# Five stages of a graph network as one program, with the passes of neighbouring stages interleaved

## The diff under test

The five stages become one program. Each stage now gives a function `step(j, par, n)` for each engine, that is one slot of one pass. In the last three passes of a stage (j = 15, 16, 17) every slot is followed by the same slot of the next stage's passes -1, 0 and 1. There is one block, no wait for all stores between two stages, and no clearing between them: two sets of semaphores take turns, and a set is cleared in pass 3 of the following stage. Every place where a stage could overwrite what the one before still uses gets a wait on that stage's counter (`after`).

```diff
-def pipeline(nc, eng, quads, iteration, start=2):
-
-    for j in range(-1, start):
-        iteration(j, j % 2)
-    with nc.Fori(start, quads - 3, 2, engines=[eng.engine], hint_back_edge=True) as j:
-        iteration(j, 0)
-        iteration(j + 1, 1)
-    for j in range(quads - 2, quads + 2):
-        iteration(j, j % 2)
+def run(nc, eng, steps, starts, quads):
+    def whole_pass(step, j, par):
+        for n in range(SLOTS):
+            step(j, par, n)
+
+    for k, step in enumerate(steps):
+        for j in range(-1 if k == 0 else 2, starts[k]):
+            whole_pass(step, j, j % 2)
+        with nc.Fori(starts[k], quads - 3, 2, engines=[eng.engine], hint_back_edge=True) as j:
+            whole_pass(step, j, 0)
+            whole_pass(step, j + 1, 1)
+        for j in range(quads - 2, quads + 2):
+            for n in range(SLOTS):
+                step(j, j % 2, n)
+                if k + 1 < len(steps) and j >= quads - 1:
+                    steps[k + 1](j - quads, j % 2, n)
...
+    def after(self, eng, name, count):
+
+        if self.prev is not None:
+            eng.wait_ge(self.prev.own[name], count)
...
+    def end_prev(self, sp, j, last):
+
+
+        if self.prev is None or not (isinstance(j, int) and j == 3):
+            return
+        self.prev.wait_stores(sp)
+        if last:
+            return
+        sp.wait_ge(self.proj_done, self.TILES * 3)
+        sp.wait_ge(self.hT_hi_done, G * 4)
+        sp.wait_ge(self.hT_lo_done, G * 4)
+        sp.wait_ge(*self.pool_passed)
+        self.prev.clear_set(sp)
```

The buffers of all stages now lie at fixed offsets in one shared area, chosen by which of them die early. The ring of quads of `x` shrinks in `l1b` (4 to 3), `l2` (6 to 5) and `l3` (6 to 5). The PSUM banks, the buffers of the turned activations (`hT_hi`, `hT_lo`) and those of `adj` are the same for all stages:

```diff
+        self.hT_hi, self.hT_lo = ([sb(f"hT_{half}{i}", [P, C, G * P], F32R) for i in range(2)] for half in ("hi", "lo"))
+        bank = lambda name: ctx.enter_context(nc.psum_tensor(name, [P, 512], F32))
+        self.ps_t, self.ps_proj = bank("ps_t"), [bank(f"ps_proj{i}") for i in range(2)]
+        self.banks = ctx.enter_context(nc.psum_tensor("banks", [P, 5, 512], F32))
```

The next stage's weights are split as soon as the last projection with the old ones is done, and each projection waits for its own matrix alone, no more for all three:

```diff
+    def next_to_split(self, j, n):
+
+        if not isinstance(j, int):
             return []
+        return [(i, self.TILES * (self.quads - 1) + self.LAST_USE[i] + 1) for i, slot in enumerate(self.NEXT_SLOTS)
+                if j == self.quads - 1 + slot // SLOTS and n == slot % SLOTS]
```

In `l1a`, whose attention uses buffers that `l0` gives up late, the attention of pass 1 is put off to slots 6 to 15 and the turning of the first two quads' `adj` to slots 6 and 12:

```diff
+    def lagging(j):
+
+
+        return first_layer and isinstance(j, int) and j == 1
+
+    LAG, LAG_RIGHT, LAG_LEFT = 6, [6, 12], 10
+
+    def back_slots(j, n):
+
+        if not lagging(j):
+            return [n]
+        return [s for s in range(SLOTS) if LAG + s * (SLOTS - LAG) // SLOTS == n]
```

More of the change, by code:

```diff
@@ L199, in __init__ @@
         self.ident = consts["ident"]
         self.consts = consts
+        self.k, self.prev = k, prev
         self.x_in, self.x_out, self.adj_in, self.h_in = x_in, x_out, adj, h_in
-        self.sems = []
+        self.own, self.free = {}, list(shared.sets[k % shared.SETS])
+        self.next_first = next_first
         self.norm = norm
-        self.first, self.k = first
         self.weights, self.m0, self.M = weights, first_matrix, matrices
-        own = range(weights.SHARED, matrices)
-        self.w_hi = weights.hi + [self.sb(f"w_hi{m}", [P, C, D], F32R) for m in own]
@@ L209, in __init__ @@
[L209 to L224, removed]
@@ L230, in __init__ @@
+        self.ps_t, self.ps_proj = shared.ps_t, shared.ps_proj
         s = self.sem
@@ L258, in clear_semaphores, with at @@
[L258 to L269, removed]
+    def at(self, name, shape, dt, offset):
+        return self.nc.alloc_sbuf_tensor_at(f"{self.name}_{name}", shape, dt, offset=self.shared.base + offset)
@@ L281, in first_to_split, with ring @@
-    def first_to_split(self, j, n, slots):
-        if not isinstance(j, int) or n not in slots:
-            return []
[L286 to L296, removed]
+    def ring(self, q):
+        if isinstance(q, int):
+            return self.x[:, (q + self.ring_from) % self.ring_quads, :, :]
+        return self.x[:, bass.ds((q + self.ring_from) % self.ring_quads, 1), :, :].rearrange("p a g d -> p (a g) d")
@@ new lines, in clear_set @@
+    def clear_set(self, sp):
+        numbers = sorted(s.num for s in self.own.values())
+        while numbers:
+            first = last = numbers.pop(0)
+            while numbers and numbers[0] == last + 1:
+                last = numbers.pop(0)
+            sp.sem_clear(range(first, last + 1))
+    def end_prev(self, sp, j, last):
[9 more added lines that the diff above has]
+        self.prev.clear_set(sp)
@@ new lines, in load_weights @@
+    def load_weights(self, sp, j, n):
+        if self.k == 0 and isinstance(j, int) and j == -1 and n == 0:
+            for i in range(self.M):
+                self.weights.load(sp, i)
+        m = self.m0 + self.M
+        if isinstance(j, int) and j == self.quads - 2 and n == 0:
+            self.weights.load(sp, m)
+            self.weights.load(sp, m + 1)
+        if isinstance(j, int) and j == self.quads - 1 and n == 8:
+            self.weights.load(sp, m + 2)
+        if isinstance(j, int) and j == self.quads and n == 8 and m + 4 == len(self.weights.matrices):
+            self.weights.load(sp, m + 3)
@@ L302, in x_of, with first_at, load_first_quad @@
     def x_of(self, q):
[L304 to L317, removed]
+        return self.first if isinstance(q, int) and q == 0 else self.ring(q)
+    def first_at(self):
+        return 16 * (self.k + 1 - (self.k > 2))
+    def load_first_quad(self, sp, j):
+        if self.k == 0 and isinstance(j, int) and j == -1:
+            sp.dma_start(self.first[:], quad_of(self.x_in, 0)).then_inc(self.shared.first_landed, 16)
+        if isinstance(j, int) and j == self.quads - 2 and self.next_first is not None:
             sp.wait_ge(self.stored[0], 16)
@@ L320, in load_next, with landed @@
                 sp.wait_ge(self.hT_turned, G * (self.quads - 1))
[L321 to L338, removed]
+            sp.dma_start(self.first[:], quad_of(self.next_first, 0)).then_inc(self.shared.first_landed, 16)
+    def landed(self, q, par):
+        count = dmas(q, par)
+        return count if self.k == 0 or self.h_in is not None or par == 1 else count - 16
     def load_x(self, sp, q, par):
@@ L377, in norm_stats @@
         if g == 0 and isinstance(q, int) and q == 0:
-            self.first.wait(dve, self.k)
+            dve.wait_ge(self.shared.first_landed, self.first_at())
         elif g == 0:
-            dve.wait_ge(self.x_landed[par], dmas(q, par))
+            dve.wait_ge(self.x_landed[par], self.landed(q, par))
         xg = self.x_of(q)[:, g, :]
@@ L388, in norm_eps @@
             dve.wait_ge(self.rstd_ready, q)
+        elif self.prev is not None and self.prev.norm:
+            self.after(dve, "rstd_ready", self.quads)
         moments(self.nc.vector, dve, self.stats_done, G * (q + 1), self.st, self.mom, self.neg_mean, self.var,
@@ L399, in norm_rstd @@
             pool.wait_ge(self.hn_done, G * q)
+        elif self.prev is not None and self.prev.norm:
+            self.after(pool, "hn_done", G * self.quads)
         self.nc.gpsimd.tensor_tensor(self.rstd[:], self.ve[:], self.consts["neg_half"][:, 0:G],
@@ L445, in take_hT_hi @@
         self.wait_hT_free(act, q, g)
+        if self.prev is not None and isinstance(q, int) and q < 2:
+            self.prev.wait_hT_free(act, self.quads + q, g)
         self.nc.scalar.activation(self.hT_hi[par][:, :, g * P:(g + 1) * P], chunks(self.bank_of_h(q, g)), ACT.Relu)\
@@ L507, in attention_phase @@
     PIECES = TILES * C
-    ph = Phase(nc, ctx, name, quads, consts, x_in, x_out, adj, weights, m0, first, 3 if masked else 4,
-               ring_quads=RING if masked else RING + 2)
-    ph.TILES = TILES
-    sb, ps, sem, real = ph.sb, ph.ps, ph.sem, ph.real
+    own = {} if masked else dict(own_weights=(30720, 118784), ring_quads=5, occupants={q: q + 11 for q in range(5)})
+    ph = Phase(nc, name, quads, shared, consts, k, prev, x_in, x_out, adj, weights, m0, 3 if masked else 4, **own, **front)
@@ L577, in wait_bank @@
             pe.wait_ge(v_taken, G * (j - 1) + 3 + t)
+        elif t < 2 and prev is not None:
+            prev.wait_proj_free(pe, t)
         elif 2 <= t < 2 * C + 2:
@@ L644, in scores, with tensor @@
+                ph.end_prev(sp, j, not masked)
+            elif n == 8:
+                ph.load_weights(sp, j, n)
+            elif n == 10 and draining(j):
+                ph.store_x(sp, j - 2, par)
+        return step
+    def tensor(pe):
         def scores(q, par, g):
@@ L652, in scores @@
                 pe.wait_ge(scores_taken, 1)
+            if isinstance(q, int) and e == 0 and not masked:
+                after(pe, "ex_done", GRAPHS)
+                after(pe, "nmax_done", GRAPHS)
+                after(pe, "atT_done", GRAPHS)
+                after(pe, "cs_made", GRAPHS - 1)
             for k in range(2):
@@ L708, in values @@
                 pe.wait_ge(rows_ready if masked else oT_lo_done, e)
+            elif not masked:
+                after(pe, "cs_made", GRAPHS)
             for c in range(C):
```

(201 more changed lines are left out.)

1236 lines of the change are left out of this document (635 added, 601 removed).

## The program it belongs to

```python
h = jnp.maximum(_layernorm(x, axis=-1), 0.0)
x = x + _L0_gnn_ref(h, adj, Wq, bq, Wk, bk, Wv, bv, beta)    # 12 heads, masked softmax
h = jnp.maximum(_layernorm(x, axis=-1), 0.0)
x = x + _L1_gnn_ref(h, adj, ...)     # two sub-layers: the kernel's stages l1a and l1b
h = jnp.maximum(_layernorm(x, axis=-1), 0.0)
x = x + _L2_gnn_ref(h, adj, ...)     # h @ h.T, softmax, times adj; three projections
h = jnp.maximum(_layernorm(x, axis=-1), 0.0)
x = x + _L3_gnn_ref(h, adj, ...)     # 12 heads, adj as bias, output projection
return x
```

## Where the time went without the edit

| | before |
|---|---|
| median of 3 runs | 2829.1 us (2828.99 to 2832.12) |
| the profiled execution | 2830.2 us, span 2828.4 us |
| TensorE (PE) busy | 2596.3 us, 92% |
| VectorE (DVE) busy | 2154.3 us, 76% |
| ScalarE (ACT) busy | 1571.5 us, 56% |
| GpSimd (POOL) busy | 1518.3 us, 54% |
| mean granted clock of TensorE | 0.966 |
| transfers | 176.14 MB, 62 GB/s |

### One profiled run, no edit

The page is one execution under the profiler, slowest core; times in us unless marked ns, Lnnn a source line. Parts: engine busy times, 40 slices in busy tenths (PEclk is TensorE's granted clock), DMA queues, the critical chain, the costliest instruction groups (busy, mean ns, idle before and its releaser), DMA issues. The chain is left out here.

```text
span 2828.4 us, 61668 instructions
## 1 busy us (share of the span) xinstructions
PE 2596.3 (92%) x19392; PEld 2254.2 (80%) x19392; DVE 2154.3 (76%) x4930; ACT 1571.5 (56%) x4413; POOL 1518.3 (54%) x1789
## 2 busy tenths in 40 slices
PE   7999999969999995999998699999948999999996
PEld 5888888858888885999897588888827877877875
DVE  5888888757888875777777578788757888888876
ACT  5878888754545442445444233434326776767765
POOL 2666666642434342345455044544536777777775
PEclk9999999979999997999999799999969999999999
DMA  3111111121121213132332311121220111101100
GB/s 96 52 53 52 52 52 52 56 92 42 52 78 54 76 59 103 64 111 77 108 100 86 100 56 63 52 78 41 70 97 16 53 34 44 52 26 52 41 17 35
DMA packets 146992, 176.14 MB, mean 62 GB/s; under 512 B 5825, under 2 KB 146881, under 8 KB 146881
## 3 DMA queue, kind: packets, MB, share of 16 engines
q1 hardware_dynamic: 146880, 174.74, 18.9%
HBM read 111.81 MB, written 62.91 MB: 62 GB/s over the span
## 5 line engine op out<-in xcount | busy, mean ns | idle before, releaser
L789 ACT ACTIVATE l_sc<-l_sc,l_nm 128x128 f32<-128x128 f32 x1536 | 537.0, 393 | 167.2 <-POOL l_fold L1041 124.6
L1041 POOL TENSOR_TENSOR l_fold<-l_fold 128x384 f32<-128x384 f32 (+4 forms) x704 | 346.0, 492 | 51.0 <-POOL l_fold L1041 0.8
L478 PE MATMUL l_ps_proj<-w_hi,l_hT_hi 128*128 128x384 f32 x960 | 362.8, 378 | 10.7 <-DVE l_lin L1846 8.1
L1041 POOL TENSOR_TENSOR l_fold<-l_sc 128x768 f32<-128x768 f32 x128 | 236.6, 1849 | 194.0 <-DVE l_rc L898 110.7
L479 PE MATMUL l_ps_proj<-w_lo,l_hT_hi 128*128 128x384 f32 x960 | 323.8, 337 | 0.0
L480 PE MATMUL l_ps_proj<-w_hi,l_hT_lo 128*128 128x384 f32 x960 | 323.7, 337 | 0.0
L469 PE MATMUL l_ps_proj<-l_hT_hi,w_hi 128*128 128x512 f32 x576 | 245.1, 425 | 13.3 <-DVE l_hT_lo L454 10.9
L696 PE MATMUL l_ps_r<-ident,l_sc 128*128 128x128 f32 x1536 | 208.8, 283 | 44.5 <-DVE l_sc L918 13.8
L696 PEld LDWEIGHTS l_ps_r<-ident,l_sc 128*128 128x128 f32 x1536 | 177.8, 145 | 73.4 <-issue 31.3
L471 PE MATMUL l_ps_proj<-l_hT_hi,w_lo 128*128 128x512 f32 x576 | 228.6, 397 | 0.0
L470 PE MATMUL l_ps_proj<-l_hT_lo,w_hi 128*128 128x512 f32 x576 | 228.1, 396 | 0.0
(11 more groups left out here) (282 smaller groups left out, 7811.6 us busy)
## 6 DMA issues: line engine op xcount, KB each, us to landing
l_x<-mid SPq DMA_DIRECT2D x32, 768.0 KB, 5.1
mid<-l_x SPq DMA_DIRECT2D x30, 768.0 KB, 3.9
l_x<-in_x_dram SPq DMA_DIRECT2D x16, 768.0 KB, 4.6
l_adj<-in_adj_dram SPq DMA_DIRECT2D x48, 256.0 KB, 3.0
l1a_x<-mid SPq DMA_DIRECT2D x16, 768.0 KB, 6.9
l1b_x<-mid SPq DMA_DIRECT2D x16, 768.0 KB, 6.7
h_mid<-l1a_cs SPq DMA_DIRECT2D x15, 768.0 KB, 4.6
mid<-l1b_x SPq DMA_DIRECT2D x15, 768.0 KB, 7.9
```

What stands on the lines that cost most here:

```text
L478: mm(out, hi, self.w_hi[m][:, c, :], start=(c == 0), stop=False)
L789: last = nc.scalar.activation(sc[g % 2][:, i, c, :], sc[g % 2][:, i, c, :], ACT.Exp, bias=nm[g % 2][:, i, c:c + 1], **row_sum)
L1041: nc.gpsimd.tensor_tensor(out, wide[:, :, :, 0:n], wide[:, :, :, n:2 * n], ALU.add).then_inc(folded, 1)
```

## Timing with the edit

Faster: a run takes 3.8% less time than it did.

The kernel took 2721.68 us (median of 4 runs, 2717.78 to 2723.17) against 2829.62 us before (2828.99 to 2832.12): 107.9 us less, a ratio of 0.9615 with a 95% interval of 0.9598 to 0.9631.

A forecast was written before the change was run, and what follows sets the result against it. Chains of dependence, not engine capacity, bound the joints: 133 us idle TensorE plus 35 to 42 us stretched matmuls, some 170 us; VectorE's work allows 119 or more. Taking 125: 2829 - 125 = 2704 us, 8 times in 10 between 2668 and 2750.

The forecast's parts named there:

- The main cause: At the four joints, laying one stage's drain over the next one's fill saves 125 us of TensorE's waiting.
- The barrier: Between stages, the change also takes away the barrier, the waits for last stores and the clearing; no separate size given.
- The clock term: Around the joints, some 35 to 42 us of TensorE's 127 busy us are matmuls stretched by the low clock.
- the 170 us: Idle TensorE and stretched matmuls around the four joints, together some 170 us.
- The idle term: In three stretches of 60 us and one of 80 us around the joints, TensorE is idle 133 us.
- The floor that the forecast set by VectorE's own work: Joint stretches shrinking only to VectorE's own work would save 119 us; its slack in neighbouring passes allows more, towards 170.
- the reasons to stay below 170: Against the saving at the joints: in-order queues, shared buffers and banks, smaller rings, a lagged first pass; no size each.
- The slower end: Reused buffers or banks stall the interleaved queues, some 8 us longer a joint, about 2860 us; chance of slower 0.05.

The follow-up runs named there:

- Whole passes in turn: Changed kernel with whole passes interleaved at the joints, not slots: a stage's pass 15, the next stage's pass -1, then 16, 0, 17, 1; 2835.74 us.

## Review

### Why the prediction was right, and where its sum was off

**The main cause.** The forecast was 2704 us, between 2668 and 2750; the kernel took 2721.7, and the saving was 107.9 us where 125 were forecast. The cause named was that the drain of one stage and the fill of the next are chains of dependence that leave TensorE idle, and that laying one over the other fills them. That is shown: with all else of the change in place and only the order of the joint passes put back (one stage's last three passes, then the next stage's first three, still without a barrier) the kernel took 2857.7 us, 136.0 us more than slot by slot. (Some of its waits for the last stage's stores are stricter too; that was not tried alone, and is likely worth a few us.) TensorE's idle time in the four joints, each taken from the first projection of a stage's quad 14 to that of the next stage's quad 4, is 60.9 us slot by slot, 150.7 in the kernel before and 173.9 in turn. Most of what went is the fill: TensorE waited 79.7 us for a stage's first rows in the kernel before and waits 12.9 us after, at the program's start alone, 66.8 us less. Its waits for the attention weights of `l1a` and `l1b` went from 23.6 to 12.7 us.

**The barrier.** The forecast named the barrier, the waits for the last stores and the clearing beside the overlay, without a price for each. They are worth little: a block for each stage took 2865.8 us, the same order without the barriers 2857.7, 8.1 us for four joints. The clearing was in neither of the two; the traces give some 2 us for it. A queue that may run on gains little, since the next stage's operations stand behind the drain in it: after `l1a` the load of the next stage's first quad was issued 0.1 us after the last store even without a barrier, and TensorE waited 19.4 us for it.

**The grain.** The forecast argued from passes whose work adds up, named in-order queues only as something that holds ready work back, and said nothing of how finely the passes have to be mixed. That was the largest gap in it. Whole passes in turn took 2835.7 us, no gain over the 2831.2 of the kernel before beside it; groups of four slots 2794.9; single slots 2721.7. TensorE's queue is in order, and a graph's attention is a chain of TensorE, VectorE, ScalarE and back with holes of 2 to 4 us. Only matmuls that stand in the queue between two links can fill such a hole; in the kernel after, twelve projection matmuls stand there. The holes are one part of it. With groups of four slots TensorE waits 22.0 us for attention weights, against 12.7 slot by slot, and 24.5 us against 5.5 until VectorE has read the bank `ps_t`, which both stages share. How the 73.2 us between these two orders divide was not tried by changing one engine's order alone.

**The clock term.** The forecast put the matmuls stretched by the low clock at 35 to 42 us and counted them whole in the 170 us that it saw as the most to be had. TensorE's busy time in the joints fell by 24.0 us, from 764.6 to 740.6. The cost before was sized well; what was missing is that some of it stays. These are the sums over all stretches of the four joints in which the granted clock was 0.50, first before, then after (us, then busy us by engine):

```profile
sum 180.90, PE 74.24 PEld 55.95 DVE 86.30 ACT 45.86 POOL 63.42; mean PE 8.25 PEld 6.22 DVE 9.59 ACT 5.10 POOL 7.05
```

```profile
sum 27.20, PE 24.64 PEld 22.33 DVE 19.04 ACT 11.54 POOL 10.81; mean PE 3.52 PEld 3.19 DVE 2.72 ACT 1.65 POOL 1.54
```

A run of like matmuls starts one every 0.32 us there and one every 0.17 us at the full clock (L1276 to L1278), so that about half of that busy time is stretching: an estimate of 37 us before and 12 us after, 25 us less, which is the 24.0 that the joints show. Of the 181 us before, 107 were idle time, where the clock costs nothing; of the 27 us that stay all but 3 are busy. The Trainium skill, "TensorE: Matmul & The Clock Gate", section "What's actually happening", says that the clock is at its low level by default and activity releases it; the trace agrees in that in the 20 us from 1080 in the kernel before the clock is 0.50 (1.2 of 2.4 GHz) with TensorE busy 2.93 us, and is at 0.97 to 1.00 in the joints of after.

**The idle term.** 133 us of idle time were counted in four narrow stretches; over the wider joints it is 150.7 us, of which 89.8 went. What is left ends with VectorE in most cases, as in the last joint (the three longest waits of TensorE):

```profile
PE banks L788 <- DVE l_sc L1026: 9.6, 4, 4.9
PE ps_proj L530 <- DVE hT_lo L515: 3.9, 1, 3.9
PE banks L1988 <- DVE l_atT L2111: 2.9, 2, 2.0
```

The floor that the forecast set by VectorE's own work, 119 us of saving, lies near the 113.8 us that the joints gave, but VectorE is not full there: it is busy 186.1 of 236.6 us in the last joint, 79%, and 75 to 78% in the others. It does not lack time; that it is late because its own queue is in order too is the likely reading, and was not tried. The agreement with 119 is a coincidence. The 125 us themselves were a choice between 119 and 170 and no sum, so that how near they came is in part luck.

**What the rest of the change costs.** The forecast gave no price to what is not the overlay; the smaller rings and the lagged first pass stood among the reasons to stay below 170. Each stage in its own block, with the new buffers, rings, weight splits and way of the last quad, took 2865.8 us against 2831.2: 34.6 us more, though the clearing between the stages was no longer in it. Two parts of that are still there slot by slot. The tail of the last stage, which nothing overlays, takes 143.7 us in blocks and 145.3 us slot by slot, against 139.3 before. And from the start of quad 14's projections to the end of quad 15's, `l1a` takes 64.3 us after and 54.1 before, of which 64.2 are there in blocks too. Together that is 16 us. The kernel is 17.7 us slower than forecast; the 12 us of stretched matmuls that stay would do for most of that as well, so which of them it was can't be told. Within the 10 us of `l1a` VectorE stands still for 5.07 us at the first instruction after `l1a`'s loop, and TensorE then waits 3.4 us for it; before, it stood still for 2.08 us, 15 us later in the pass. How the rest divides between the weight splits that moved into the busy pass 15, the longer way of the last quad and the smaller rings was not measured.

**The slower end.** The forecast's way to 2860 us was that reused buffers tie the new stage to the old one's end. Slot by slot the joints came out 113.8 us shorter instead. But the same kernel with its joint passes in turn is at 2857.7 us: the change would have been a loss had only its order been coarser.

### What to carry to other kernels

Where two phases meet and the profile shows the busiest engine idle in holes of a few us with a low clock, price the order of the instructions, not the barrier: here the barriers were worth 8 us and the order 136. Mix the two phases as finely as the links of the dependence chain lie apart in the in-order queue; passes in turn gave 16% of it and groups of four slots 46%. For a forecast, cut the stretch at the same work on both sides, count of the clock's cost only what the new order takes away, since the low stretches that stay are the busy ones (12 of 37 us here), and give the rearranging that makes the overlay possible a price of its own.

### What the runs showed of the hardware that was not expected

Behind the loops of two stages VectorE stands still with nothing to wait for that the profile shows. In `l1a` it is at the first instruction behind the loop: 5.07 us in the changed kernel, 5.03 in blocks, 5.09 in turn, 5.18 pass by pass, 5.11 with four slots and 5.08 with its code shifted by 128 instructions. In `l1b` it is one pass, some 32 us, later, at the first instruction of pass 15: 4.73 to 5.08 us in five of these six, and none of over 1 us in blocks. In the kernel before there are 2.08 us, 15 us behind the end of `l1a`'s loop, and 1.16 us, 9 us behind that of `l1b`. Summed over all standstills of over 1 us that have no cause in the profile, VectorE and ScalarE lose 27.2 us in the changed kernel and 7.7 before; right behind four of them TensorE waits 3.4, 3.1, 4.6 and 2.7 us. The Trainium skill, "Runtime: NRT & Kernel Launch", section "Instruction fetch mechanics", says that an engine's instructions are streamed in blocks read ahead in sequence, and that a taken branch out of them stops it for a fetch. That the trace moves blocks of instructions at 978.3 us, inside the standstill from 975.0 to 980.1 us, and at 1455.5 and 1456.4 us, inside the one that ends at 1457.4, fits a fetch. A branch is near the first of the two alone, so that leaving the loop is not the whole cause. That the length stays the same with the code 128 instructions further on speaks against a mere matter of where the code lies. Why it is 2 us in one program and 5 us in the other stays open.
